# Causal attention with gating: how the row maxima are put together after the score banks

## The diff under test

The buffer mx gets six slots for each head and tile, where it had four. The four first take the maxima of the banks, as before; the last two hold constants: both are 0, except that the fifth is -1e30 in the last row of the last tile. One reduction over five slots then gives the maximum that counts the masked positions only where there are any, and one over six slots gives the same with 0 counted always. Both stay positive in sign; ScalarE's copy out of the turned bank multiplies by -1. The buffers zrow, mred and mmax are gone, and mneg is now called mtop. TensorE turns mtop as it did mneg. GpSimd prepares the constants with one instruction where it took three.

```diff
@@ max_banks: the stride of the slots is MXC in place of CT
+MXC = CT + 2
...
-                banks.append(([(h, i, f * CW, CW)], slice(h, h + 1), slice(i * CT + f, i * CT + f + 1)))
+                banks.append(([(h, i, f * CW, CW)], slice(h, h + 1), slice(i * MXC + f, i * MXC + f + 1)))
...
-        zrow = sbuf(pc, "zrow", [P, HQ, NT], F32)
-        mx = sbuf(pc, "mx", [P, HQ * NT, CT], F32)
-        mred = sbuf(pc, "mred", [P, HQ * NT], F32)
-        mmax = sbuf(pc, "mmax", [P, HQ * NT], F32)
-        mneg = sbuf(pc, "mneg", [P, 2 * HQ * NT], F32R)
+        mx = sbuf(pc, "mx", [P, HQ * NT, MXC], F32)
+        mtop = sbuf(pc, "mtop", [P, 2 * HQ * NT], F32)
...
-            g.memset(zrow[:], 0.0).then_inc(const_c, 1)
-            pool.wait_ge(const_c, 4)
-            g.affine_select(out=zrow[:], in_=zrow[:], compare_op=ALU.is_gt, fill=-BIG, base=P - 1,
-                            pattern=[[0, HQ], [0, NT]], channel_multiplier=-1).then_inc(const_c, 1)
-            pool.wait_ge(const_c, 5)
-            g.memset(zrow[:, :, 0:NT - 1], 0.0).then_inc(const_c, 1)
+            masks_none = mx[:].rearrange("p (h t) c -> p h t c", h=HQ)[:, :, NT - 1, CT]
+            g.affine_select(out=masks_none, in_=masks_none, compare_op=ALU.is_gt, fill=-BIG, base=P - 1,
+                            pattern=[[0, HQ]], channel_multiplier=-1).then_inc(const_c, 1)
...
-                        a.copy(mrow[half][i][:], all_banks[max_bank(n)][0:HQ * HALF, 0:P]).then_inc(mrow_done, 1)
+                        a.mul(mrow[half][i][:], all_banks[max_bank(n)][0:HQ * HALF, 0:P], -1.0).then_inc(mrow_done, 1)
...
             def row_maxima(m, half):
-                e, tiles, cols = 2 * m + half, slice(half * HALF, (half + 1) * HALF), slice(half * HQ * HALF, (half + 1) * HQ * HALF)
+                tiles = slice(half * HALF, (half + 1) * HALF)
                 at = 2 * half * HQ * HALF
                 dve.wait_ge(mx_done, START + m * NMB + (NMB if half else NLOW))
-                v.tensor_reduce(mred[:, cols].rearrange("p (h t) -> p h t", h=HQ),
-                                mx[:].rearrange("p (h t) c -> p h t c", h=HQ)[:, :, tiles, :], AX.X, ALU.max).then_inc(mred_done, 1)
-                dve.wait_ge(mred_done, 2 * e + 1)
-                v.tensor_tensor(mmax[:, cols].rearrange("p (h t) -> p h t", h=HQ), mred[:, cols].rearrange("p (h t) -> p h t", h=HQ),
-                                zrow[:, :, tiles], ALU.max).then_inc(mred_done, 1)
-                dve.wait_ge(mred_done, 2 * e + 2)
-
-                v.tensor_scalar(mneg[:, at:at + HQ * HALF], mmax[:, cols], -1.0, None, ALU.mult).then_inc(mneg_done, 1)
-                v.tensor_scalar(mneg[:, at + HQ * HALF:at + 2 * HQ * HALF], mmax[:, cols], 0.0, -1.0, ALU.max, ALU.mult).then_inc(mneg_done, 1)
+                slots = mx[:].rearrange("p (h t) c -> p h t c", h=HQ)[:, :, tiles, :]
+                for i in range(2):
+                    top = mtop[:, at + i * HQ * HALF:at + (i + 1) * HQ * HALF].rearrange("p (h t) -> p h t", h=HQ)
+                    v.tensor_reduce(top, slots[:, :, :, 0:CT + 1 + i], AX.X, ALU.max).then_inc(mtop_done, 1)
...
-                        pe.wait_ge(mneg_done, 2 * (2 * m + half) + i + 1).then_inc(pe_waited, 1)
-                        t.transpose(bank[0:HQ * HALF, 0:P], mneg[:, at:at + HQ * HALF].bitcast(F32), ident[:]).then_inc(M_full, 1)
+                        pe.wait_ge(mtop_done, 2 * (2 * m + half) + i + 1).then_inc(pe_waited, 1)
+                        t.transpose(bank[0:HQ * HALF, 0:P], mtop[:, at:at + HQ * HALF], ident[:]).then_inc(M_full, 1)
```

## The computation

```python
def _L0_attn_ref(x, Wq, Wk, Wv, Wo):
    HEADS = 16
    B, T, _ = x.shape
    q = (x @ Wq).reshape(B, T, H, Dh)
    k = (x @ Wk).reshape(B, T, H, Dh)
    v = (x @ Wv).reshape(B, T, H, Dh)
    scores = jnp.einsum('bthd,bshd->bhts', q, k)
    mask = jnp.tril(jnp.ones((T, T), dtype=scores.dtype))
    scores = scores * mask
    attn = jax.nn.softmax(scores / T ** 0.5, axis=-1)
    out = jnp.einsum('bhts,bshd->bthd', attn, v).reshape(B, T, H * Dh)
    return out @ Wo
...
x = L0_attn_x
xn = _layernorm(x, axis=-1)
s = _L0_attn_ref(xn, L0_attn_Wq, L0_attn_Wk, L0_attn_Wv, L0_attn_Wo)
g = _silu(_L0_ffn_ref(xn, L0_ffn_weight, L0_ffn_bias, L0_ffn_ln_gamma, L0_ffn_ln_beta))
x = x + s * g
```

## Where the time went without the edit

| | |
|---|---|
| time, median of 3 | 1740.84 us (1734.95 to 1741.97) |
| profiled execution, its own time | 1743.55 us |
| its span in the profile | 1741.7 us |
| mean granted TensorE clock | 0.935 |
| busy: PE, DVE, ACT, POOL | 91%, 66%, 44%, 50% |
| chain of waits: PE, DVE | 70%, 14% |
| chain of waits, line 1040 (mmax) | 2% |
| sum of two steps' weights by GpSimd (line 718), 308 times | 1970 ns each |
| reduction of one psM bank (line 1027), 722 times | 683 ns each |
| table load of ScalarE, four in all | 1283 ns each |

### Its profile

How to read it: one execution, slowest core, us unless ns; L and a number is a source line. 1 busy time by engine, 2 the same in 40 slices (tenths; PEclk the granted TensorE clock), 3 DMA queues, 4 the chain that set the end, 5 groups by cost and what they waited for, 6 DMA issues and landing times.

```text
span 1741.7 us, 24932 instructions
## 1 busy us (share of the span) xinstructions
PE 1583.3 (91%) x8674; PEld 934.4 (54%) x8674; DVE 1152.0 (66%) x2496; ACT 773.3 (44%) x1611; POOL 872.7 (50%) x724
## 2 busy tenths in 40 slices
PE   4899999995899999999899999999999999899876
PEld 3787777774445444444444444444444444433655
DVE  7566666642886777777767777777777777700566
ACT  4323222321015565565555555655555556567211
POOL 0000000002016677677766767767667768767541
PEclk8999999998557999999999999999999999989988
DMA  5455665456930044115205403503504500131898
GB/s 181 133 177 168 193 194 186 142 168 166 221 84 20 19 91 122 32 48 125 73 20 113 113 19 80 144 14 82 140 14 92 127 28 19 53 107 31 258 333 290
DMA packets 109979, 201.37 MB, mean 116 GB/s; under 512 B 14368, under 2 KB 32288, under 8 KB 108832
## 3 DMA queue, kind: packets, MB, share of 16 engines
q1 hardware_dynamic: 98768, 177.79, 37.3%
q10 hardware_dynamic: 11088, 22.02, 3.8%
HBM read 123.22 MB, written 76.28 MB: 115 GB/s over the span
## 4 chain that ended last, share of the span: by engine, by line
PE 70%; DVE 14%; DMA 5%; issue 4%; ACT 2%; POOL 2%; SPq 1%; ACTq 0%; POOLq 0%; DVEq 0%
PE psO L1280 15%; PE psS L1257 15%; PE psM L1232 12%; PE psP L1174 10%; PE psL L1286 6%; PE psP L1187 5%; DMA gr<-gate 3%; DVE psM L1024 3%; PE psP L1198 3%; DVE mx L1027 3%; DVE mmax L1040 2%; PE psT L1129 2%; PE psL L1295 2%; POOL acc L718 2%; ACT Pb L837 1%
## 5 line engine op out<-in xcount | busy, mean ns | idle before, releaser
L837 ACT ACTIVATE Pb<-psS 128x512 f32<-128x512 f32 (+3 forms) x1101 | 504.9, 531 | 399.2 <-PE psS L1257 382.5
L718 POOL TENSOR_TENSOR acc<-acc,Pb 128x1024 f32<-128x1024 f32 (+2 forms) x308 | 597.4, 1970 | 131.9 <-PE psO L1280 101.2
L1027 DVE TENSOR_REDUCE mx<-psM 128x1 f32<-128x512 f32 x722 | 458.5, 683 | 181.7 <-PE psM L1232 181.6
L1232 PE MATMUL psM<-Ks,Qs 96*128 96x512 f32 (+3 forms) x1218 | 441.7, 398 | 71.1 <-DVE mx L1027 26.4
L1257 PE MATMUL psS<-Qs,Ks 97*128 97x512 f32 (+1 forms) x1223 | 474.8, 408 | 12.4 <-ACT Pb L837 6.6
L1257 PEld LDWEIGHTS psS<-Qs,Ks 97*128 97x128 f32 x1223 | 231.8, 195 | 286.7 <-issue 128.0
L1232 PEld LDWEIGHTS psM<-Ks,Qs 96*128 96x128 f32 x1218 | 235.0, 199 | 141.0 <-DVE mx L1027 55.5
L1024 DVE CUSTOM_DVE_ANT_0 psM<-psM,negm 128x128 f32<-128x128 f32 (+3 forms) x496 | 234.4, 524 | 102.0 <-PE psM L1232 101.5
L1280 PE MATMUL psO<-Pb,Vs 128*32 128x512 f32 (+3 forms) x2304 | 278.4, 555 | 6.1 <-POOL Pb L701 6.1
L701 POOL TENSOR_SCALAR_AFFINE_SELECT Pb<-Pb 128x256 f32<-128x256 f32 x240 | 94.7, 407 | 172.5 <-ACT Pb L837 170.4
L665 POOL TENSOR_TENSOR rstd<-ve,mhalf 128x4 f32<-128x4 f32 x16 | 16.1, 1009 | 322.5 <-DVE ve L926 322.5
(11 more groups left out here) (109 smaller groups left out, 1784.1 us busy)
## 6 DMA issues: line engine op xcount, KB each, us to landing
Qs<-q_hi SPq DMA_DIRECT2D x32, 512.0 KB, 12.9
Ks<-k_hi SPq DMA_DIRECT2D x32, 512.0 KB, 10.9
xt<-in_L_attn_x SPq DMA_DIRECT2D x8, 1024.0 KB, 6.1
q_hi<-st_hi SPq DMA_DIRECT2D x32, 256.0 KB, 3.1
q_lo<-st_lo SPq DMA_DIRECT2D x32, 256.0 KB, 3.1
k_hi<-st_hi SPq DMA_DIRECT2D x32, 256.0 KB, 4.0
k_lo<-st_lo SPq DMA_DIRECT2D x32, 256.0 KB, 4.3
v_quad<-vs SPq DMA_DIRECT2D x32, 256.0 KB, 3.3
```

The lines of the kernel that those rows point to most:

```text
L718: g.tensor_tensor(to[:, :, o:], to[:, :, o:], Pb[s % RING][:, heads, o:], ALU.add).then_inc(sum_done, 1)
L837: a.activation(weights(s, h)[:, o:], score_bank(s * HQ + h, last)[:, o:], ACT.Exp, scale=SCALE).then_inc(exp_done, 1)
L1027: ins = v.tensor_reduce(flat[:, heads, slots], bank[:, 0:ns * w].rearrange("p (a b c) -> p a b c", a=nh, c=w), AX.X, ALU.max)
L1232: ins = t.matmul(bank[:, z * w:(z + 1) * w], Q[0:STACK, h, tile * P:(tile + 1) * P], K[0:STACK, h, k0:k0 + w], start=(z == 0), stop=(z == ...
```

## Forecast, written ahead of the run

The prediction took the attention stage to be bound by TensorE, which soon waits when VectorE pauses. Savings of 34 us of waits and 17 us of lower clock, less 5 us, made 46 us: 1695 us, range 1682 to 1711.

## On the chip

New time over old: 0.9723, so faster.

The kernel before took 1737.89 us and the changed one 1688.47 us, in medians of four runs each (1729.87 to 1741.97, and 1685.33 to 1693.23). The ratio is 0.9723, with a 95% interval of 0.9678 to 0.9769: 49.4 us, or 2.8%, faster.

What follows compares the result with a forecast made beforehand.

Steps and rivals of the forecast that it cites:

- The reduction beside them isn't held: VectorE's row-maxima steps: the reduction, reading one SBUF operand, costs a steady 0.286 us; widened ones estimated at 0.33 and 0.36 us.
- The two-input maximum is held up by GpSimd, and the multiplication behind it sometimes: VectorE's row-maxima steps: GpSimd's adding holds the maximum (median 2.7, maximum 4.4 us); the following multiplication sometimes takes 2.8 us.
- The sum: Whole forecast saving: 34 us of TensorE's waits plus 17 us of lower clock, 51 us, less 5 us, 46 us.
- waits for others: TensorE's waits for other buffers, GpSimd's sums above all, that replace the removed ones: 5 us taken off the saving.
- The first term: TensorE's waits for VectorE in the attention stage: 22.6 us after drawn-out maxima plus 11.7 us of others, 34 us saved.
- The 7.5 us wait: One of seven other TensorE waits (19.2 us together), left out of the saving as having another cause.
- The second term: TensorE's granted clock drops after long stalls: 5.8 us at 0.51 lose about 2.8 us, six times, 17 us saved.
- ScalarE's scaled copy might need a table of its own: Strongest counter-case: two 1.283 us loads for each of 32 copies, 82 us more on ScalarE; 1777 us if all showed.

## Review

### Why the prediction was right

**The main cause.** The kernel before lost its 49 us because three of VectorE's four small instructions in each row-maxima step, the two-input maximum and the two multiplications, were held up by GpSimd's instructions, in 14 of the 16 steps; the reduction wasn't. The maximum over 32 numbers lasted 2.4 us on average and up to 4.4 us, and it lasted 0.19 us in the median once GpSimd's sums beside it were cut to 8 columns. With the sums cut, the kernel before and the changed one differ by 1.1 us (1675.48 and 1674.35 us), and with the full sums by 49.4 us.

**The reduction beside them isn't held.** Right. All 32 reductions of the changed kernel take 319 to 345 ns. A variant with four steps and two waits, as in the kernel before, but of reductions only, took 1691.7 us, against 1688.5 us for the changed kernel; so neither the number of steps nor their waits was the cost.

**The two-input maximum is held up by GpSimd, and the multiplication behind it sometimes.** Right that both are held, but the weight given to them was incomplete: the multiplications alone suffice. With only them put back on VectorE the first took a median of 4.3 us, and the kernel 1737.2 us, level with the kernel before (1.0004, 0.9982 to 1.0026). With only the maximum put back it took 1726.3 us, against 1688.5 us without it. So it took both halves of the change, the maximum folded into a reduction and the sign moved to ScalarE: without the first some 38 of the 49 us are missing, without the second all of them. The prediction also set the reduction apart as reading one SBUF operand; that is not what separates it from the others, since the multiplications read one SBUF operand too. The Trainium skill, page "SBUF — State Buffer", section "Who interferes with whom", says that a VectorE instruction with two SBUF inputs, or one in a two-port mode such as `tensor_scalar` can enter, contends with GpSimd over a shared pair of ports, and that `tensor_reduce` never does on trn2. The traces agree that the first two forms are held and the third isn't: at the longest they took 4.4 us, 4.4 us and 0.35 us. In which mode the multiplications ran no trace shows.

**The sum.** The prediction had 34 us of TensorE's waits, 17 us of time at the lower clock, and 5 us given back to other waits: 46 us. From the two traces, all counted over the whole span:

| term | forecast | before | after | difference |
|---|---|---|---|---|
| TensorE waits for VectorE over psM | -34 us | 47.6 us | 8.1 us | -39.5 us |
| TensorE's busy time for the same 8674 matmuls | -17 us | 1583.3 us | 1563.8 us | -19.5 us |
| waits for others (GpSimd's masks 6.1 to 11.9, ScalarE's exponentials 6.6 to 7.7) | +5 us | 12.7 us | 19.6 us | +6.9 us |
| the rest of TensorE's idle time | 0 | 98.1 us | 100.0 us | +1.9 us |
| sum | -46 us | 1741.7 us | 1691.5 us | -50.2 us |

The first term was 5 us short, most of it because the rows behind it began at 600 us and left out one stall of 3.8 us that ended at 591 us. The 7.5 us wait that the prediction set aside as another cause is indeed still there.

The second term came near partly by luck. That the clock falls after the long stalls is right, and in the changed kernel the same place runs at 1.00; the matmuls are the same, and only their duration fell (those into psO from a mean of 555 to 538 ns). But the forecast multiplied one stretch of 5.8 us at 0.51 by six. There were seven long stalls, and only two had so long a stretch behind them. These are the 10 us after the first and after the third of them, in the kernel before (stretch, length, busy of PE, PEld, DVE, ACT, POOL, granted clock, DMA):

```profile
590.70:600.70 10.00, 9.96 (x54) 3.82 (x58) 5.82 (x11) 3.31 (x10) 1.63 (x4) 0.83 0.02 3
868.90:878.90 10.00, 9.95 (x46) 4.14 (x50) 5.22 (x10) 3.30 (x10) 1.40 (x4) 0.72 0.02 5
```

Five of the seven are like the first and lose 1.7 us each, two like the third and lose 2.8: an estimated 14 us together. Another 5 us come from stalls that the prediction left out of this term: after three of the seven shorter ones (1.5 to 2.8 us) the mean clock of the next 10 us is also 0.83.

**ScalarE's scaled copy might need a table of its own.** It doesn't: there are four table loads before and four after, and the copy takes 256 ns, where the plain one took 246 (medians).

The forecast was 1695 us; the 6.5 us to the measured 1688.5 are, but for rounding, the 3.4 us by which the sum was too small (46 and 49.4), and a reference of 1737.9 where the earlier runs gave 1740.8.

### What to carry to other kernels

Look at the minimum, the median and the maximum of a small VectorE instruction, not at its mean: 0.19, 2.7 and 4.4 us for 32 numbers is a wait and not work, and where its end coincides with the end of a GpSimd instruction it is worth changing the form. Beside a busy GpSimd keep VectorE's glue steps in forms that were not held here (`tensor_reduce`, with constants as extra slots of its input, or an operation with an input in PSUM), and give signs and scales to a copy that ScalarE makes anyway. And where TensorE works only three banks ahead, as here, a VectorE instruction held for 4.4 us cost TensorE a stall of 3.8 us, plus 1.7 to 2.8 us (an estimate from the rows above) at the lower clock after it.

That an input in PSUM helps even with two inputs is seen in the kernel before, where 31 of these 32 additions start inside one of GpSimd's sums (ns min/median/max):

```profile
L1063 DVE TENSOR_TENSOR E<-psL,E x32: 678/680/692, 544.3 to 1616.6; 128x512 f32<-128x512 f32 x32
```

### What the runs showed of the hardware that was not expected

A held instruction is sometimes let in at the end of the GpSimd instruction that it meets, but more often only when several have passed. One of the longest cases in the kernel before, in the timelines of GpSimd and of VectorE:

```profile
857.88 9.36 POOL L718 TENSOR_TENSOR acc<-acc,Pb 128x1024 f32<-128x1024 f32 x4
867.19 0.77 POOL L701 TENSOR_SCALAR_AFFINE_SELECT Pb<-Pb 128x256 f32<-128x256 f32 x2
```

```profile
863.62 4.38 DVE L1040 TENSOR_TENSOR mmax<-mred,zrow 128x32 f32<-128x32 f32 x1
```

Four sums, some 2.4 us each, end at 860.2, 862.6, 864.9 and 867.2 us. The maximum starts at 863.62, passes the ends at 864.9 and 867.2 and the first mask too, and is through at 868.00, 0.04 us after the second mask, when GpSimd had no work left. The Trainium skill, page "SBUF — State Buffer", section "SBUF: two separate sides", has the pair held for one whole instruction, with the other engine blocked for that long; here an instruction was held over up to four of GpSimd's, and the measurement decides. What decides at which end it gets in was not tried. In the kernel before, the seven maxima of 4.4 us end like this one, once GpSimd is idle, and the two of 2.7 us once GpSimd has come to its IOTA, which reads no operand. Those two had started 0.3 us before a sum's end, and so had five others, which were let in at that end. A multiplication was held past the IOTA too: one that started at 548.08 us, inside a sum, lasted to 550.88, where the sum ended at 550.33 and the IOTA ran from 550.29 to 550.84.

No wait of GpSimd for VectorE shows: its sums take 1970 ns on average in the kernel before and in the changed one. As VectorE's instructions here need only 0.2 us each when nothing holds them, a short wait on that side could hardly be seen.
